# Graph attention: SP's register loads for the row copies, eight positions per instruction and six limits per instruction

### What is the reference?

```python
h = (x @ W_att).reshape(n, H, D)
a_src = jnp.einsum('nhc,hc->nh', h, att_src)
a_dst = jnp.einsum('nhc,hc->nh', h, att_dst)
e = a_src[src] + a_dst[dst]
e = jnp.where(e > 0, e, SLOPE * e)
m = jax.ops.segment_max(e, dst, num_segments=n)
e = jnp.exp(e - m[dst])
s = jax.ops.segment_sum(e, dst, num_segments=n)
alpha = e / (s[dst] + SM_EPS)
msg = alpha[:, :, None] * h[src]
out = jax.ops.segment_sum(msg, dst, num_segments=n)
```

### What was edited?

Before, SP loaded one register for the limit of a unit and then, ahead of each of the eight copies, one register for its position. Now one call with an access pattern of eight elements loads all eight positions of a unit before its waits, and one with six elements loads the limits of the next six units at the head of each loop turn. The list `need` is lengthened so that six can be read in the last turn as well. Copies, waits and stores stay as they are.

```diff
-        need, gate = lists[:, 0:NQ], lists[:, NQ:NQ + NG2 * P]
+        need, gate = lists[:, 0:KW * P // QUAD], lists[:, KW * P // QUAD:KW * P // QUAD + NG2 * P]
...
-                        e.dma_start(need[:, :], place_d[1:2, 0:NQ * QUAD].rearrange("n (j r) -> n j r", r=QUAD)[:, :, QUAD - 1])\
+                        e.dma_start(need[:, :], place_d[1:2, :].rearrange("n (j r) -> n j r", r=QUAD)[:, :, QUAD - 1])\
...
-                    def load(i, u):
+                    def loaded(t, at, n, low, high):
+                        return nc.values_load_multi_w_load_instructions(
+                            t[0:1, bass.ds(at, n)], [mybir.EngineType.SP], min_val=low, max_val=high,
+                            skip_runtime_bounds_check_because=SMALL_SUM)[1]
+
+                    def load(i, u, units):
                         j = i * RING + u
-                        units = nc.values_load(need[0:1, bass.ds(j, 1)], [mybir.EngineType.SP], min_val=1, max_val=TU,
-                                               skip_runtime_bounds_check_because=SMALL_SUM)
+                        cols = loaded(place, j * QUAD, QUAD, 0, (TRING * QUAD - 1) * ROW)
                         e.wait_ge(s_sum, j + 1)
                         e.wait_ge(s_there, units)
                         for r in range(QUAD):
-                            col = nc.values_load(place[0:1, bass.ds(j * QUAD + r, 1)], [mybir.EngineType.SP], min_val=0,
-                                                 max_val=(TRING * QUAD - 1) * ROW,
-                                                 skip_runtime_bounds_check_because=SMALL_SUM)
-                            e.dma_start(rows[u][:, r, :], flat[:, bass.ds(col, ROW)]).then_inc(s_got[u], 16)
+                            e.dma_start(rows[u][:, r, :], flat[:, bass.ds(cols[r], ROW)]).then_inc(s_got[u], 16)
...
                     def turn(i, u):
+                        if u == 0 and i is not ROUNDS:
+                            units[:] = loaded(need, i * RING + 1, RING, 1, TU)
                         if real(*at(i, u, 1)):
-                            load(*at(i, u, 1))
+                            load(*at(i, u, 1), units[u])
                         if real(*at(i, u, -6)):
                             store(*at(i, u, -6))
-                    load(0, 0)
+                    units = [None] * RING
+                    load(0, 0, loaded(need, 0, 1, 1, TU)[0])
                     sweep(e, turn, 6)
```

### Where does the old version spend its time?

How to read it: one execution, slowest core, us unless ns; L and a number is a source line. 1 busy time by engine, 2 the same in 40 slices (tenths; PEclk the granted TensorE clock), 3 DMA queues, 4 the chain that set the end, 5 groups by cost and what they waited for, 6 DMA issues and landing times. The chain is left out here.

```text
span 8755.0 us, 119059 instructions
## 1 busy us (share of the span) xinstructions
PE 4987.1 (57%) x30691; PEld 3836.2 (44%) x30691; DVE 5681.4 (65%) x16230; ACT 2416.2 (28%) x3983; POOL 5923.5 (68%) x5314
## 2 busy tenths in 40 slices
PE   5888888888769999456666666666682000000000
PEld 3545544445457787446666666666671000000000
DVE  6888888888789999457777777777782222222221
ACT  0111101111035555135555555555531000000000
POOL 4888888888855555357766666666225777777776
PEclk8888888888779999655555555555555555555555
DMA  3333333333321111144444444444321222222221
GB/s 85 36 35 35 33 35 35 35 35 35 24 78 23 22 23 22 20 78 88 87 85 84 85 84 85 85 85 84 71 87 49 49 54 54 53 50 54 53 50 49
DMA packets 921201, 484.93 MB, mean 55 GB/s; under 512 B 821927, under 2 KB 835729, under 8 KB 919038
## 3 DMA queue, kind: packets, MB, share of 16 engines
q0 software_dynamic: 309120, 199.89, 20.0%
q1 hardware_dynamic: 609692, 277.54, 11.7%
q10 hardware_dynamic: 2304, 6.55, 0.2%
HBM read 218.77 MB, written 185.20 MB: 46 GB/s over the span
## 5 line engine op out<-in xcount | busy, mean ns | idle before, releaser
L892 POOL DMA_INDIRECT acc<-val,idx x1240 | 1919.1, 1548 | 417.0 <-issue 372.2
L1991 POOL DMA_INDIRECT tile_rows<-att_row_table,src_by_tile x1612 | 1637.9, 1016 | 803.6 <-issue 477.3
L1142 POOL DMA_INDIRECT rows_l<-relation_table,idx x1612 | 1533.2, 951 | 509.2 <-issue 491.0
L1155 DVE SCALAR_TENSOR_TENSOR run<-run,mask,rows_l 128x64 f32<-128x64 f32 x1612 | 459.6, 285 | 1568.6 <-DMA rows_l<-relation_table,idx 1513.1
L701 PE MATMUL banks<-part 128*128 128x490 bf16 (+1 forms) x5580 | 1297.5, 392 | 0.0
L1191 PE MATMUL banks<-run,link 128*128 128x64 f32 x98 | 21.1, 421 | 2043.8 <-PEq L1122 2043.8
L2104 PE MATMUL banks<-rows_l,prob 128*128 128x65 f32 x4032 | 920.3, 420 | 44.8 <-ACT piece_part L2042 34.7
L2104 PEld LDWEIGHTS banks<-rows_l,prob 128*128 128x128 f32 x4032 | 879.1, 330 | 105.7 <-issue 89.3
L1191 PEld LDWEIGHTS banks<-run,link 128*128 128x128 f32 x98 | 21.0, 333 | 2044.5 <-issue 2044.5
L1293 POOL DMA_INDIRECT gathered_rows<-h_table,gathered_index x600 | 577.8, 963 | 446.8 <-ACT gathered_index L1403 273.1
L701 PEld LDWEIGHTS banks<-part 128*128 128x128 bf16 x5580 | 583.9, 107 | 638.6 <-issue 153.6
(11 more groups left out here) (403 smaller groups left out, 10323.8 us busy)
## 6 DMA issues: line engine op xcount, KB each, us to landing
rows_l<-tile_rows SPq DMA_DIRECT2D x2016, 38.5 KB
piece_sums<-kept_l SPq DMA_DIRECT2D x252, 264.0 KB
running_sums<-run SPq DMA_DIRECT2D x62, 832.0 KB, 3.5
attr<-in_edge_attr SPq DMA_DIRECT2D x61, 624.0 KB, 3.7
tile_rows<-att_row_table,src_by_tile POOLq DMA_INDIRECT x1612
rows_l<-relation_table,idx POOLq DMA_INDIRECT x1612, 2.4
acc<-val,idx POOLq DMA_INDIRECT x1240, 3.2
gathered_rows<-h_table,gathered_index POOLq DMA_INDIRECT x600
```

The lines of the kernel that those rows point to most:

```text
L892: e.indirect_dma_start(acc_d[k], bass.IndirectOffsetOnAxis(ap=idx[h][:, r:r + 1], axis=0), val[h][:, r, :], None, compute_op=ALU.add).then ...
L1142: e.indirect_dma_start(gbuf[h][:, r, :], None, table, bass.IndirectOffsetOnAxis(ap=idx[h][:, r:r + 1], axis=0))\
L1155: e.scalar_tensor_tensor(run[h][:, r, :], before_row, mask[h][:, r:r + 1], row, ALU.mult, ALU.add).then_inc(s_step, 1)
L1991: e.indirect_dma_start(gathered[:, g % TRING, r, :], None, hx_d, bass.IndirectOffsetOnAxis(ap=src_col[:, t:t + 1], axis=0))\
```

### How fast was the old version?

| | before |
|---|---|
| median of 3 runs | 8764.23 us (8762.01 to 8765.58) |
| the profiled execution | 8756.73 us, span 8755.0 us |
| busy in the span: PE / DVE / ACT / POOL | 4987.1 / 5681.4 / 2416.2 / 5923.5 us |
| first and last gather of the attention stage | 3803.7 and 6211.5 us |
| first and last row copy issued by SP (L2254) | 3817.0 and 6305.3 us |
| last `kept_l` store issued (L2260) | 6339.1 us |
| first DMA of the stage behind it | 6346.3 us |

### What was expected?

The prediction took SP's instruction stream to bound the attention stage, then GpSimd's gathers: 292 us less to the last gather, about 50 less in the tail, 30 more for slower gathers, about 310 less: 8455 us, range 8395 to 8560.

### Did it help?

Run time went down by 3.0%.

| | before | after |
|---|---|---|
| median | 8763.67 us (8762.01 to 8765.58) | 8500.64 us (8498.21 to 8501.12) |
| ratio | | 0.9699, 95% interval 0.9682 to 0.9716 |
| span of the profiled execution | 8755.0 us | 8499.2 us |
| busy: PE / DVE / ACT / POOL | 4987.1 / 5681.4 / 2416.2 / 5923.5 us | 4908.0 / 5673.5 / 2417.1 / 6014.6 us |
| first and last gather of the stage | 3803.7 and 6211.5 us | 3807.0 and 6023.6 us |

The kernel is 263 us faster (medians of four runs each). In the two profiled executions the span shrank by 255.8 us and the start of the next stage moved by 256.8 us: all of it lies in the attention stage.

What follows compares the result with a forecast made beforehand.

Steps and rivals of the forecast that it cites:

- Step 1: Attention stage before the change: SP's instruction stream sets the pace, at about 9.9 us per unit.
- Step 2: SP's register loads: each costs about 0.49 us, so removing most of them saves 3.8 us per unit.
- The SP cycle of about 6.1 us: SP in the attention stage after the change: about 6.1 us per unit, up to 7 with a slower eight-register load.
- The way to the slower side: SP's load of eight costs eight single loads plus a fixed part, or blocks: 8790 us; chance of slower 0.02.
- Step 3: Attention stage after the change: GpSimd's gathers become the limit, 8.4 us per unit, last gather near 5920 us, 292 us less.
- 30 us set aside: GpSimd's gathers after the change: 30 us allowed against the gain for slower gathers beside a busier VectorE.
- Step 4: Stretch behind the attention stage's last gather: its 135 us shrink by about 50, as GpSimd runs less far ahead.
- Sum: Whole kernel: the gains and the allowance together give about 310 us less, 8455 us predicted.

Runs made afterwards that it cites:

- control: The kernel before, or the kernel after, with only a lower clamp of 1 on two waited registers and two semaphore increments per unit on SP: 8768.82 and 8492.64 us.

### Why was the prediction right, and where its terms were off?

**The main cause.** Before the change SP's own instruction stream set the pace of the attention stage, 9.9 us per unit, because each of the eight copies of a unit had a register load ahead of it; with all eight positions in one load SP needs 7.3 us per unit on average, the pace passes to GpSimd's gathers at 8.8 us per unit, and the kernel goes from 8763.7 to 8500.6 us. Two pairs of runs show it. Loading only the positions together took 315 us off its control (8768.8 to 8453.5 us). Leaving out half of GpSimd's gathers was worth nothing before the change (8761.6 against 8768.8 us of the control) and 339 us after it (8153.6 against 8492.6 us).

**Step 1, SP is the limit: held.** The prediction read it from eight copies in 7.6 us, where seven issues without loads took 3.2 us, and from ScalarE's 603 us of waiting for copied rows. Its 10.40 us from one unit's first copy to the next belong to the unit at the head of a loop turn; the other five take 9.8 to 10.0, and the sum rightly used the mean of 9.9. With half of the gathers gone GpSimd merely waited, 1026 us, for ring space.

**Step 2, the price of a load, 0.49 us: a third too high for the positions, a tenth too low for the limit.** It was the pitch of the copies, 1.02 us, less 0.53 for an issue. The pitch after the change is 0.65 us, (5.03 - 0.5) / 7, so a position's load with its arithmetic cost 0.37 us; the trace has 0.267 us for the load instruction itself. Ahead of a unit's first copy the gap shrank by 0.54 us when the limit's load was taken out. The SP cycle of about 6.1 us (up to 7 with a slow load of eight) was really 6.9 for five units and 9.2 for the one at the head of each loop turn, where the six limits are loaded, so 7.3 on average (from the stretches of the kernel after in which SP did not wait: copies 5.03, 0.35 to the store, 0.38 for it, then 1.14 or 3.4). The forecast had no term for that head. That error cost nothing in the step to GpSimd's pace, as the mean still lies under 8.8 us; that it did not matter is luck, not working. The way to the slower side, a load of eight that costs eight single ones, didn't occur for the positions (0.73 us against 8 x 0.27), but it did for the six limits: 1.92 us, as six times 0.32.

**Step 3, what takes over: GpSimd, held; its pace was the term that was mis-sized.** The forecast was 1.31 us per gather and a last gather near 5920 us, with 30 us set aside for slower gathers beside a busier VectorE. Measured: (6023.6 - 3807.0) / 1611 = 1.376 us per gather and a last one at 6023.6 us, so 188 us earlier than before instead of 292. The mean of 1014 ns taken from the trace before was not a property of the gather. It has two parts, seen in GpSimd's and VectorE's rows of the kernel after:

```profile
5002.20 1.37 DVE L2200 TENSOR_TENSOR_SCAN running<-run,piece_part 128x585 f32<-128x585 f32 x1
5002.29 2.03 POOL L1991 DMA_INDIRECT tile_rows<-att_row_table,src_by_tile  x1 [0.30 <-issue]
...
5004.62 0.95 POOL L1991 DMA_INDIRECT tile_rows<-att_row_table,src_by_tile  x1 [0.30 <-issue]
```

A gather takes 0.944 us, unless it starts under VectorE's 1.37 us scan (and not in its last 0.2 us); then it ends 0.75 us after the scan's end (5003.57 + 0.75 = 5004.32). From 4100 us on that holds for each of the 213 gathers above 1 us in the kernel after and each of the 160 before. Before, a scan cost its gathers 0.48 us on average, and 42 of 181 scans met none, as GpSimd was often waiting for ring space; with GpSimd never pausing it is 0.84 us, and 3 of 202 scans met none (4100 to 5900 us). At 6.5 gathers per scan that is 0.84 / 6.5 - 0.48 / 6.5 = 0.056 us per gather, times 1612 = 90 us, against the 30 us set aside. With one operand of the scan taken from PSUM (its sums left out) no gather took longer than 0.997 us, and the kernel took 8304.5 us, 188 us less. The Trainium skill, page "SBUF — State Buffer", section "SBUF: two separate sides", says that a VectorE operation with two SBUF inputs and a GpSimd operation that reads SBUF exclude each other on the ports they share, for the whole instruction. The traces agree for gathers that start under the scan: only the scan with both inputs in SBUF takes them above 1 us, while the 128x1024 operations, with one operand in PSUM, do not (the scan's place is the only one where a gather of more than 1 us starts, 213 of 213). The other direction doesn't show as a longer instruction: 96 scans of the kernel after started while a gather ran, and each took 1.37 us; whether some started later for it is not shown.

**Step 4, the tail: held, a little larger.** Behind the last gather 66 us are left (6023.6 to 6089.5) instead of 135; 50 less were forecast and 69 came.

**Sum.** Forecast: 292 us less to the last gather, 50 less in the tail, 30 more for slower gathers, 312 in all. Measured in the two traces: 188 less to the last gather and 69 less in the tail, 257 in all (263 by the medians). The gathers fell 74 us short of the forecast's net 262; 60 of these are the hold-ups beyond the 30 us set aside, 3 the later start of the stage, and 6 the gaps between gathers, ring space left out (438.0 + 52.4 us after, 477.3 + 7.0 us before); the last 5 stay open.

**What the prediction did not see: half of the change works against the other.** Grouping the limits gave 48 us when it was alone (8768.8 to 8720.3 us), since it took 0.54 us off five units of six, and 1.3 us of that was lost at the head of each loop turn. On top of the grouped positions it costs 39 us (8453.5 to 8492.6 us). SP's mean is not the price, since it needs less per unit with both parts (7.3 us) than with the positions alone (8.0); the profile has the loss in GpSimd's gathers, which are held 0.79 us per scan instead of 0.58. The scans come every 8.6 us, 114 of 207 intervals within 8.0 to 8.5 us, with the positions alone; with both, 82 of 203 are under 7.6 us and 114 between 9 and 11 us. With both parts SP takes 9.2 us at the head of a turn, more than GpSimd's 8.8. That SP's stop of 1.9 us in each turn of six units makes this uneven rhythm, and the rhythm the poorer meeting of scans and gathers, fits these numbers but was not tested by itself.

### What carries over to other kernels?

Read an issuing engine's pace from its timeline even if it is never listed as busy, and look up the register loads there one by one: their price per register differed by a factor of three and a half between two lists in this kernel. When a change hands the pace to another engine, don't take that engine's mean duration from a stretch in which it often waited: split it into the undisturbed duration and what other engines add, and count how often the two will meet once it no longer pauses. And time the halves of a change separately: a half that helps alone can cost once the other has moved the limit.

### What did the runs show of the hardware that was not expected?

- A register load on SP took 0.267 us for one position, 0.73 us for eight positions and 1.92 us for six limits (whose list starts one element past a multiple of six). What makes the last so dear, its start, its count or its tensor, was not tried. The load of eight also depends on what stands ahead of it: 0.73 us in the kernel after, 1.23 us where a single load stands before it.
- The clamp and the two semaphore increments per unit cost SP 0.02 us in the kernel before (gap from store to copy 1.61 to 1.63 us) and 0.15 us in the kernel after (1.14 to 1.29 us); 0.13 had been estimated from the 43 ns of one register operation.
- An indirect gather of 0.944 us that starts under a 1.37 us scan with two SBUF operands, before its last 0.2 us, ends 0.75 us after the scan, up to 2.08 us in all; with one operand in PSUM it takes 0.947 us.
